# Two pairs of PSUM banks for the score maxima of groups 2 and 3 in a two-layer attention and mixture-of-experts kernel

**Profile.** The page is one execution under the profiler, slowest core; times in us unless marked ns, Lnnn a source line. Parts: engine busy times, 40 slices in busy tenths (PEclk is TensorE's granted clock), DMA queues, the critical chain, the costliest instruction groups (busy, mean ns, idle before and its releaser), DMA issues. The chain is left out here.

```text
span 515.6 us, 11155 instructions
## 1 busy us (share of the span) xinstructions
PE 409.7 (79%) x2716; PEld 293.8 (57%) x2731; DVE 287.0 (56%) x1228; ACT 238.0 (46%) x693; POOL 166.6 (32%) x283
## 2 busy tenths in 40 slices
PE   8888899999887679899989778883698778887710
PEld 4334334444677449889985444542287768777700
DVE  6962247675545841111111988877147766777746
ACT  2252344253340126566653423311178878888714
POOL 6100000032503715555552002556404443444420
PEclk9896999999787879999999797888789989999955
DMA  4745010102100446766644200112434454544236
GB/s 126 226 108 187 0 47 4 45 22 67 39 5 22 125 118 161 188 183 186 195 147 134 53 2 10 38 43 64 150 90 130 131 134 118 150 128 147 82 85 187
DMA packets 52886, 52.50 MB, mean 102 GB/s; under 512 B 7843, under 2 KB 38135, under 8 KB 52823
## 3 DMA queue, kind: packets, MB, share of 16 engines
q1 hardware_dynamic: 46056, 41.29, 29.5%
q0 software_dynamic: 4544, 9.61, 5.4%
q10 hardware_dynamic: 2223, 0.90, 0.6%
HBM read 38.68 MB, written 13.08 MB: 100 GB/s over the span
## 5 line engine op out<-in xcount | busy, mean ns | idle before, releaser
L539 POOL DMA_INDIRECT yslots<-v_heads,ret x78 | 80.2, 1028 | 99.8 <-issue 26.9
L1182 ACT ACTIVATE v_heads<-ps,vec_t 128x128 f32<-128x128 f32 x312 | 89.3, 369 | 37.6 <-PE ps L574 36.7
L574 PE MATMUL ps<-w,v_heads 128*128 (+1 forms) x702 | 95.3, 275 | 6.8 <-DVE v_heads L1736 4.9
L574 PEld LDWEIGHTS ps<-w,v_heads 128*128 128x128 f32 x702 | 87.6, 193 | 11.8 <-DVE v_heads L1736 8.4
L574 PE MATMUL ps<-xs_t,w 128*128 128x128 f32 x624 | 86.6, 283 | 0.0
L574 PEld LDWEIGHTS ps<-xs_t,w 128*128 128x128 f32 x624 | 79.1, 199 | 0.0
L531 POOL DMA_INDIRECT xslots<-rows,row_both x32 | 30.9, 966 | 135.6 <-DVE row_both L1579 116.1
L574 PE MATMUL ps<-pick,nothing 128*128 128x512 bf16 x205 | 59.0, 448 | 12.3 <-DVE packed_i L1613 6.7
L1724 DVE TENSOR_TENSOR v_heads<-ps,b_all 128x128 f32<-128x128 f32 x39 | 11.4, 291 | 77.4 <-PE ps L574 75.7
L531 POOL DMA_INDIRECT xslots<-v_heads,row_both x32 | 30.9, 966 | 61.1 <-DVE row_both L1579 43.1
L574 PEld LDWEIGHTS ps<-pick,nothing 128*128 128x128 bf16 x213 | 23.7, 114 | 40.8 <-issue 14.3
(11 more groups left out here) (293 smaller groups left out, 619.7 us busy)
## 6 DMA issues: line engine op xcount, KB each, us to landing
w<-in_L_ffn_W SPq DMA_DIRECT2D x78, 256.0 KB, 2.8
xs<-xslots SPq DMA_DIRECT2D x78, 66.0 KB, 1.8
k_heads<-yslots SPq DMA_DIRECT2D x8, 264.0 KB, 4.9
xn_both<-yslots SPq DMA_DIRECT2D x8, 256.0 KB, 4.9
yslots<-v_heads,ret POOLq DMA_INDIRECT x78
x<-in_x SPq DMA_DIRECT2D x4, 256.0 KB, 4.9
out<-x SPq DMA_DIRECT2D x4, 256.0 KB, 2.3
inverses<-lanes SPq DMA_DIRECT2D x3, 256.0 KB, 3.2
```

Of the source, the lines that this page charges most:

```text
L539: gp.indirect_dma_start(out=yslots[:, :], out_offset=bass.IndirectOffsetOnAxis(ap=ret[:, n:n + 1], axis=0), in_=ys[:, n * RW:(n + 1) * RW] ...
L574: return te.matmul(o, a, b, start=start, stop=stop, **kw)
L1182: last = sc_.activation(two(hid, j, F)[:, c * P:(c + 1) * P], bank(j % 2, c * P, (c + 1) * P), ACT.Gelu if k == 0 else ACT.Relu, bias=b1_t ...
```

**Old kernel.**

- median of 3 runs: 522.61 us (518.03 to 528.2)
- profiled execution: 517.4 us, span 515.6 us
- TensorE busy: 409.7 us (79%)
- VectorE busy: 287.0 us (56%)
- ScalarE busy: 238.0 us (46%)
- `attend(1)`, 64.85 to 86.63 us: TensorE busy 20.47 of 21.78 us, granted clock 1.00
- `attend(2)`, 86.63 to 110.39 us: TensorE busy 22.36 of 23.76 us, granted clock 1.00
- `attend(3)`, 110.39 to 131.60 us: TensorE busy 18.83 of 21.21 us, granted clock 1.00
- setup behind it, 131.60 to 178.00 us: TensorE busy 34.75 of 46.40 us, granted clock 0.80
- useless matmuls in `attend(3)`: four in 1.04 us

**Computes.**

```python
def _L0_xattn_ref(q_input, kv_input, key_padding_mask, W_Q, ...):
    q = (q_input @ W_Q + b_Q).reshape(B, LQ, 16, 8).transpose(0, 2, 1, 3)
    ...
    scores = q @ k^T / sqrt(8)     # masked keys to -inf, softmax, times v, W_O, added to x
...
def _route(tokens, uzman_embeddings, onbellek_durumu):
    sim = tokens @ uzman_embeddings.T
    _, local_idx = lax.top_k(sim, LOKAL_GRUP)      # 7 of 8 experts
    ...
    top_scores, top_local = lax.top_k(scores, TOP_K)   # 2 of these
    weights = jax.nn.softmax(top_scores, axis=-1)
```

**Patch.** For groups 2 and 3 (made in `attend(1)` and `attend(2)`), the units of maxima use banks 4 and 5 or 6 and 7 by a table, and a unit waits only for the last unit that used its pair. The `keep_warm` calls in the waits of `attend(1)` and `attend(2)` are gone; `attend(3)`, which makes no maxima, has three runs of them, of 6, 3 and 6 matmuls, where it had six of 2. `route_turn` goes from ahead of the second part's scores to behind them, `route_logits` from ahead of the third part's first half to behind it, and VectorE reads the logits after unit 4 instead of unit 3. ScalarE's program is the same.

```diff
+UNIT_BANKS = (4, 6, 4, 6, 4, 4, 6, 4)
...
+        def units_bank(g, n):
+
+            if g > 1:
+                return UNIT_BANKS[n]
+            return 2 if g == 0 and n % 2 else 4
...
-                b0 = 2 if g == 0 and u % 2 else 4
-                W(pe, max_read, g * 2 * TG + n - (g == 0))
+                b0 = units_bank(g, n)
+                if g < 2:
+                    W(pe, max_read, g * 2 * TG + n - (g == 0))
+                else:
+                    W(pe, max_read, g * 2 * TG + max([i + 1 for i in range(n) if UNIT_BANKS[i] == b0], default=0))
...
                 top(0)
                 scores(g, 0, (1,))
-                top(1)
                 if g > 0:
                     pe.wait_ge(sums_ready, g)
-                    keep_warm(2, 7)
-                if b >= 0:
-                    route_turn(0, b, 6)
+                top(1)
                 scores(g, 1, (0,))
                 top(2)
-                if g > 0:
-                    keep_warm(2, 7)
                 scores(g, 1, (1,))
                 top(3)
                 if b >= 0:
-                    route_logits(0, b, 7)
-                if g > 0:
-                    keep_warm(2, 6)
+                    if ahead:
+                        pe.wait_ge(max_read, (g + 1) * 2 * TG + 4)
+                    else:
+                        keep_warm(6, 6)
+                    route_turn(0, b, 6)
...
                 scores(g, 2, (0,))
                 top(4)
-                if g > 0:
-                    keep_warm(2, 6)
+                if b >= 0:
+                    if not ahead:
+                        keep_warm(3, 7)
+                    route_logits(0, b, 7)
...
                 scores(g, 2, (1,))
                 top(5)
-                if g > 0:
-                    keep_warm(2, 6)
+                if not ahead:
+                    keep_warm(6, 6)
+                if ahead and b >= 0:
+                    W(pe, r[0]["logits_read"], b + 1)
                 top(6)
-                if g > 0:
-                    keep_warm(2, 6)
                 top(7)
+                if ahead and g > 0:
+                    pe.wait_ge(max_read, (g + 1) * 2 * TG + 7)
...
# VectorE
                 top(3)
                 if g == 0:
                     read_emb()
+                top(4)
                 if b >= 0:
                     route_read(0, b, 7)
                     route_scores(0, b)
-                top(4)
                 top(5, 6)
```

**After the run.** The kernel now needs 2.2% more time.

| | before | changed |
|---|---|---|
| median, lowest to highest | 523.11 us (518.03 to 528.2) | 531.71 us (528.5 to 534.96) |
| ratio, 95% interval | | 1.0219 [1.0155, 1.0283] |
| traced execution, span | 517.4 us, 515.6 us | 534.96 us, 533.2 us |
| granted clock over the span | 0.896 | 0.864 |
| first score matmul of `attend(1)` | 64.85 us | 68.35 us |

The account below looks back on a forecast made before the run. TensorE paced the maxima in attend(1) and attend(2), but DRAM trips for the divided sums held the projection. The terms -1 + 1 + 3 = 3 us gave 525.5 us, range 518.5 to 531.5.

Parts of the forecast that it names:

- -1 us in `attend(1)`: Projection needs divided sums through unshortened DRAM trips; divide starts 6.5 us after its reciprocal, so gain 1 us, not 3.
- +1 in `attend(2)`: Routed rows' turn waits for unit 3's read, behind a DRAM-held reciprocal; exponentials start near 96 us: loss 1 us.
- +3 in `attend(3)`: Later turn delays logits to near 122.6 us; choice of experts ends near 127.2 us, then divide starts: 3 us lost.
- the strongest way to a larger loss: Waits without useless matmuls halve the clock for half of attend(1) and attend(2)'s 43 us TensorE work: 11 us more; 0.09.
- premise that the change takes the waits off TensorE: attend(1), attend(2): removing maxima waits (last 0.36 us) and 24 useless matmuls saves TensorE about 3 us per call.

**Why the prediction was wrong: the order was priced, the clock was not.**

**What failed.** The prediction said 525.5 us (518.5 to 531.5), a little slower and within 2%; measured were 531.71 us, 1.0219 [1.0155, 1.0283] times the kernel before. Its sum (-1 us in `attend(1)`, +1 in `attend(2)`, +3 in `attend(3)`) took every TensorE duration at the full clock. It named the halved clock as the strongest way to a larger loss (536 us) but gave that side 9%. That was the step that failed, together with its premise that the change takes the waits off TensorE: the waits that the traces list for TensorE in the three stages grew from 5.1 to 12.7 us. The price in that warning, 11 us, does not follow from its own condition either: half of 43 us of TensorE work at half rate would cost about 21 us. That it came out near the clock's cost in the trace, about 12.8 us below, is luck; and part of that cost fell in `attend(3)` (28.43 us against 23.25 at the full clock), which the warning left out.

**The main cause.** The change takes away the useless matmuls (fillers) of `attend(1)` and `attend(2)` and at the same time opens new waits on TensorE, up to 2.60 us, above all ahead of and behind the turn of the routed rows. With that, the granted clock of the three stages fell from 1.00 to 0.92, 0.72 and 0.76, with one stretch of 15.75 us at half rate. With useless matmuls put into the new waits, and the order and banks kept, the kernel took 521.1 us, 0.9986 [0.993, 1.0042] times the kernel before, with a clock of 1.00 in `attend(2)` and `attend(3)`. So the empty waits, by way of the clock, are the loss.

In the traces, the three stages took 81.1 us in the changed kernel against 66.8 us before. At a clock of 1.00, the same stages took 21.24 us (with fillers in `attend(1)` and `attend(3)`), 23.81 and 23.25 us (with all fillers), together 68.3 us: 1.5 us for the order, and, as an estimate from these traces, about 12.8 us for the clock in that execution. It was the longest of the four timed ones; by the medians the whole loss is 8.6 us.

The Trainium skill, page "TensorE: Matmul & The Clock Gate", section "What's actually happening", describes a clock that is at half rate by default and is released by activity, with two levels, 1.2 and 2.4 GHz. The traces agree on the two levels: four transposes took 0.66 us at the full clock and 1.12 us in the stretch that the records give as 0.50.

**Point by point, at the full clock.**
- "`attend(1)` gains 1 us, not 3, because the inverses come through DRAM": right in kind. The divide started 13.18 us behind the stage's start instead of 13.29, waiting 2.33 us for the inverses. At a clock of 1.00 the stage took 21.24 instead of 21.78 us, a gain of 0.5 us.
- "`attend(2)` loses 1 us, as the turn waits for unit 3 (the fourth unit of maxima) behind a reciprocal that DRAM holds": the wait came (2.60 us). In the kernel before, the reciprocal of 92.99 us shows no wait for a DMA; in the changed kernel it waited 1.03 us, as forecast. With the waits filled, the third part's scores started 9.83 us behind the stage's start instead of 8.78. But the last units then ran faster in two pairs of banks, and the projection started at 17.53 instead of 17.48 us: loss 0. The term was too large by 1 us.
- "`attend(3)` loses 3 us, as logits and choice of experts push the divide": the chain was right. With all waits filled, the logits were read 3.7 us later in the stage, the divide started 2.0 us later, and the stage took 23.25 us against 21.21. With the old `attend(2)` ahead of it and no fillers added it took 23.26 us. The term was 2 us, not 3.
- The sum at the full clock is then +1.5 us, not +3, and too small for the timing to show. The same kernel with its waits empty lost 2.2%.

**What could have been seen.** The prediction itself had the turn of `attend(2)` wait for a read by VectorE, and priced this only as time until the next scores. The kernel before had a clock of 0.80 in the setup behind the attend stages, where TensorE waited three times for VectorE, for 1.6 to 4.9 us, beside 1.00 in the attend stages, where useless matmuls filled the waits. That was a sign that an empty wait can cost more than its own length.

**Which part.** With `attend(2)` alone put back (one pair of banks, early turn, useless matmuls) the kernel took 524.93 us, 1.0036 [0.999, 1.0083]. With TensorE's `attend(3)` alone put back it took 533.43 us, 1.0209 [1.0133, 1.0285]. Taking away only the useless matmuls, in the old order, cost 0.5% (525.44 us). Filling only the waits of `attend(2)` left 1.0%, and filling only those of `attend(1)` and `attend(3)` left 0.7%. So the loss is spread over the empty waits, and no one of them holds it. Open is why putting `attend(3)` back gained nothing in the timed runs, although its stage was 4.8 us shorter in the trace; the rest of the execution, the same program, took 3.5 us more there.

**What to carry to other kernels.**

Count useless matmuls and waits on TensorE together: a change that removes fillers, or delays what fills a wait, is to be priced at half clock too for the stage behind it (here 30.06 instead of 23.76 us), not only by the wait's length. Ask of a second pair of buffers what the next wait is: here a trip through DRAM kept the divide where it was (13.29 to 13.18 us), so the time won on TensorE became a wait of 2.18 us ahead of the projection. And when an operation moves later on one engine, look at which queue takes its result in program order: here ScalarE's copy of the turned rows came 8.7 instead of 4.3 us into `attend(2)`, the exponentials right behind it at 9.2 instead of 5.6 us, and TensorE waited 1.69 us for them ahead of its next scores.

**What was not expected of the hardware.**

The clock fell without a long pause: with only the useless matmuls of `attend(1)` and `attend(2)` taken out of the kernel before, and no wait over 0.89 us, these two stages had a granted clock of 0.86 and 0.81. Once halved, it stayed so for 15.75 us in the changed kernel (98.40 to 114.15 us), although TensorE was busy for 14.03 us of them. And the same gaps do not always halve it: a wait of 2.60 us ahead of the turn in the changed kernel was followed by transposes at half rate (1.12 us), one of 2.62 us in the run with only `attend(1)` and `attend(3)` filled by transposes at the full one (0.66 us), with the half rate only behind the next wait, of 1.69 us. `attend(3)` with waits of 1.34 and 1.69 us had 0.76 in the changed kernel, behind a slow `attend(2)`, and 1.00 with the old `attend(2)` ahead of it.
